# Row-maxima split moved from VectorE to POOL, batch loop written out, slots rearranged

## The diff under test

POOL does the split in place of VectorE, and splits the maximum itself and not its negative; the identity matrix of the transpose has -1 on its diagonal. The loop is replaced by all 35 steps written out. In the tables of slots the maxima transposes move (groups 1 and 3 earlier), as do some of the value and query/key projections, feed-forward units, spreads, reciprocals, the additions of b2, the gathers, the first norm, the store and the residual copy. The statistics of the second norm start one slot sooner after the output projection.

```diff
-V_SLOT = {4: 0, 8: 1}
-QK_SLOT = {9: 0, 11: 1, 18: 2, 21: 3}
-MAX_SLOT = {7: 1, 15: 2, 25: 3, 35: 4}
+V_SLOT = {4: 0, 7: 1}
+QK_SLOT = {9: 0, 11: 1, 18: 2, 22: 3}
+MAX_SLOT = {5: 1, 15: 2, 24: 3, 35: 4}
 SPLIT_LAG, MAX_OUT_LAG = -2, 1
...
-INV_SLOT = {6: 1, 26: 0}
-INV_OUT_SLOT = {7: 1, 26: 0}
-NORM_SLOT = {11: 1, 31: 0}
-SPREAD_SLOT = {11: 0, 12: 1, 21: 2, 28: 3}
-STAT2_LAG, NORM2_LAG = 2, 4
-B2_SLOT = {27: 0, 29: 1}
+INV_SLOT = {5: 1, 24: 0}
+INV_OUT_SLOT = {5: 1, 29: 0}
+NORM_SLOT = {11: 1, 34: 0}
+SPREAD_SLOT = {11: 0, 12: 1, 22: 2, 26: 3}
+STAT2_LAG, NORM2_LAG = 1, 4
+B2_SLOT = {24: 0, 30: 1}
...
-GATHER_SLOT = {16: 0, 17: 1, 18: 2, 25: 3}
-LN1_STAT_SLOT = {28: 0, 33: 1}
-LN1_SLOT = {35: (0, 1), 36: (2, 3)}
+GATHER_SLOT = {16: 0, 17: 1, 23: 2, 24: 3}
+LN1_STAT_SLOT = {31: 0, 32: 1}
+LN1_SLOT = {35: (0, 1), 37: (2, 3)}
...
         def schedule(eng, iteration):
 
-            for t in (-1, 0, 1):
-                iteration(t, t % 2)
-            with eng.Fori(2, NB - 3, 2) as t:
-                iteration(Batch(t), 0)
-                iteration(Batch(t, 1), 1)
-            for t in (NB - 2, NB - 1, NB, NB + 1):
+            for t in range(-1, NB + 2):
                 iteration(t, t % 2)
...
-            pool.affine_select(out=ident16[:], in_=ident16[:], compare_op=ALU.not_equal, fill=1.0, base=0,
+            pool.affine_select(out=ident16[:], in_=ident16[:], compare_op=ALU.not_equal, fill=-1.0, base=0,
...
+            def max_split(b, g):
+
+                wait(pool, m_mm, 4, b if g else b - 1, g if g else 4)
+                pool.wait_ge(s_max, upto(b, 40, UNITS * g + UNITS))
+                src = row_max[:, g % 2, :]
+                pool.tensor_copy(m_cols[:, 0, :], src).then_inc(m_step, 1)
+                pool.wait_ge(m_step, upto(b, 16, 4 * g + 1))
+                pool.tensor_tensor(m_rest[:], src, m_cols[:, 0, :], ALU.subtract).then_inc(m_step, 1)
+                pool.wait_ge(m_step, upto(b, 16, 4 * g + 2))
+                pool.tensor_copy(m_cols[:, 1, :], m_rest[:]).then_inc(m_step, 1)
+                pool.wait_ge(m_step, upto(b, 16, 4 * g + 3))
+                pool.tensor_tensor(m_cols[:, 2, :], m_rest[:], m_cols[:, 1, :], ALU.subtract).then_inc(m_step, 1)
...
+                    if slot - SPLIT_LAG in MAX_SLOT:
+                        g = MAX_SLOT[slot - SPLIT_LAG]
+                        mb = t if g < 4 else t + 1
+                        if present(mb):
+                            max_split(mb, g % 4)
                     if present(t):
                         zero_future(t, slot)
...
-                dve.tensor_scalar(m_cols[:, 0, :], src, -1.0, None, ALU.mult).then_inc(m_step, 1)
...
-                dve.scalar_tensor_tensor(out=m_rest[:], in0=src, scalar=-1.0, in1=m_cols[:, 0, :],
-                                         op0=ALU.mult, op1=ALU.subtract).then_inc(m_step, 1)
...
-                dve.tensor_copy(m_cols[:, 1, :], m_rest[:]).then_inc(m_step, 1)
...
-                dve.tensor_tensor(m_cols[:, 2, :], m_rest[:], m_cols[:, 1, :], ALU.subtract).then_inc(m_step, 1)
...
                     max_unit(t, par, slot)
```

More of the change, by code:

```diff
@@ L120 @@
 PROJ_SLOT = {13: 0, 14: 1}
-X2T_SLOT = {19: 0, 20: 1}
-F1_SLOT = {21: 0, 23: 1, 25: 2, 27: 3, 28: 4, 32: 5, 34: 6, 37: 7}
-F2_SLOT = {3: 7, 24: 0, 27: 1, 28: 2, 33: 3, 35: 4, 37: 5, 39: 6}
+X2T_SLOT = {18: 0, 20: 1}
+F1_SLOT = {21: 0, 23: 1, 25: 2, 26: 3, 28: 4, 33: 5, 34: 6, 37: 7}
+F2_SLOT = {3: 7, 24: 0, 26: 1, 29: 2, 33: 3, 35: 4, 38: 5, 39: 6}
 Y_OUT_AT = 2
-INV_SLOT = {6: 1, 26: 0}
-INV_OUT_SLOT = {7: 1, 26: 0}
-NORM_SLOT = {11: 1, 31: 0}
-SPREAD_SLOT = {11: 0, 12: 1, 21: 2, 28: 3}
-STAT2_LAG, NORM2_LAG = 2, 4
-B2_SLOT = {27: 0, 29: 1}
-OUT_ADD_SLOT = {3: 1, 33: 0}
-STORE_SLOT = 3
-RESIDUAL_SLOT = 10
-GATHER_SLOT = {16: 0, 17: 1, 18: 2, 25: 3}
-LN1_STAT_SLOT = {28: 0, 33: 1}
-LN1_SLOT = {35: (0, 1), 36: (2, 3)}
+INV_SLOT = {5: 1, 24: 0}
[4 more added lines that the diff above has]
+B2_SLOT = {24: 0, 30: 1}
+OUT_ADD_SLOT = {3: 1, 33: 0}
+STORE_SLOT = 4
+RESIDUAL_SLOT = 9
+GATHER_SLOT = {16: 0, 17: 1, 23: 2, 24: 3}
+LN1_STAT_SLOT = {31: 0, 32: 1}
+LN1_SLOT = {35: (0, 1), 37: (2, 3)}
 OUT_BANK_GROUPS = (1, 2)
@@ L620, in normalise @@
                                       rstd[:, which, j:j + 1], ALU.subtract, ALU.mult).then_inc(done, 1)
[L622 to L629, removed]
-                dve.tensor_scalar(m_cols[:, 0, :], src, -1.0, None, ALU.mult).then_inc(m_step, 1)
-                dve.wait_ge(m_step, upto(b, 16, 4 * g + 1))
-                dve.scalar_tensor_tensor(out=m_rest[:], in0=src, scalar=-1.0, in1=m_cols[:, 0, :],
-                                         op0=ALU.mult, op1=ALU.subtract).then_inc(m_step, 1)
-                dve.wait_ge(m_step, upto(b, 16, 4 * g + 2))
-                dve.tensor_copy(m_cols[:, 1, :], m_rest[:]).then_inc(m_step, 1)
-                dve.wait_ge(m_step, upto(b, 16, 4 * g + 3))
-                dve.tensor_tensor(m_cols[:, 2, :], m_rest[:], m_cols[:, 1, :], ALU.subtract).then_inc(m_step, 1)
             def y_reciprocal(b, c):
@@ L667, in iteration @@
                                           ALU.add).then_inc(res_add, 1)
[L668 to L672, removed]
                     max_unit(t, par, slot)
```

## The computation

```python
h = jnp.take(weight, idx, axis=0)                    # 32 x 512 x 256, table of 50257 rows
# attention, 16 heads of 16, causal, with an ALiBi bias
qkv = layernorm(h) @ W_attn.T
scores = q @ k.T * D**-0.5 + slopes * (pos_k - pos_q)   # -inf where pos_k > pos_q
h = h + (softmax(scores) @ v) @ W_proj.T
# feed-forward with ternary weights
Wq = clip(round(W / (mean(abs(W)) + 1e-5)), -1, 1)
h = h + relu(layernorm(h) @ Wq1.T + b1) @ Wq2.T + b2
```

## Where the time went without the edit

| | |
|---|---|
| time, median of 3 (lowest to highest) | 2258.69 us (2254.09 to 2260.74) |
| the profiled execution | 2261.39 us, span 2259.6 us |
| PE (TensorE) busy | 2049.8 us, 91% |
| DVE (VectorE) busy | 1705.0 us, 75% |
| ACT (ScalarE) busy | 1387.5 us, 61% |
| POOL (GpSimd) busy | 1316.4 us, 58% |
| chain that ended last, by engine | PE 57%, DVE 13%, issue 10%, SPq 7%, POOL 6% |
| the four split operations on DVE, mean each (128 times) | 396, 314, 286, 297 ns; 165.5 us in all |

### Its profile

How to read it: one execution, slowest core, us unless ns; L and a number is a source line. 1 busy time by engine, 2 the same in 40 slices (tenths; PEclk the granted TensorE clock), 3 DMA queues, 4 the chain that set the end, 5 groups by cost and what they waited for, 6 DMA issues and landing times.

```text
span 2259.6 us, 60344 instructions
## 1 busy us (share of the span) xinstructions
PE 2049.8 (91%) x16562; PEld 1421.0 (63%) x16562; DVE 1705.0 (75%) x5864; ACT 1387.5 (61%) x2753; POOL 1316.4 (58%) x2189
## 2 busy tenths in 40 slices
PE   2689998999899999999999999999989989999986
PEld 2346666666666666666667666666666656666655
DVE  5678887868788777877878778787878878787761
ACT  0356665666666566666657666666666656676663
POOL 2246665656666565665656666565666556566553
PEclk9899999999999999999999999999999999999998
DMA  3233333322333232333333233332323323233310
GB/s 94 80 84 89 95 106 84 94 73 85 93 106 98 80 96 74 92 94 100 89 86 85 81 94 106 87 97 79 85 81 106 103 77 94 74 92 94 96 41 26
DMA packets 190312, 197.18 MB, mean 87 GB/s; under 512 B 44058, under 2 KB 165018, under 8 KB 189850
## 3 DMA queue, kind: packets, MB, share of 16 engines
q1 hardware_dynamic: 183764, 175.81, 27.5%
q0 software_dynamic: 6144, 16.79, 2.7%
HBM read 37.85 MB, written 17.83 MB: 25 GB/s over the span
## 4 chain that ended last, share of the span: by engine, by line
PE 57%; DVE 13%; issue 10%; SPq 7%; POOL 6%; ACT 4%; DMA 3%; DVEq 0%; POOLq 0%; ACTq 0%
PE pv_bank L882 11%; PE st_bank L841 9%; PE s_bank L864 8%; PE acc_bank L970 8%; PE ffn_bank L950 8%; SPq L315 6%; PE front_bank L899 5%; DVE s_bank L598 5%; PE front_bank L909 4%; PE front_bank L890 2%; POOL h_lo L445 2%; DVE xn L619 2%; DMA q_aug<-m_parts 2%; POOL prob L432 1%; DVE m_rest L632 1%
## 5 line engine op out<-in xcount | busy, mean ns | idle before, releaser
L598 DVE CUSTOM_DVE_ANT_0 s_bank<-s_bank,mask 128x512 f32<-128x512 f32 (+3 forms) x2048 | 963.5, 513 | 211.5 <-PE s_bank L864 203.7
L520 ACT ACTIVATE prob<-st_bank 128x512 f32<-128x512 f32 x1280 | 739.0, 597 | 299.0 <-PE st_bank L841 288.8
L432 POOL TENSOR_SCALAR_AFFINE_SELECT prob<-prob 128x256 f32<-128x256 f32 (+1 forms) x1280 | 453.4, 364 | 564.9 <-ACT prob L520 561.1
L841 PE MATMUL st_bank<-q_aug,k_aug 112*128 112x128 bf16 (+3 forms) x3584 | 514.9, 249 | 52.3 <-issue 35.0
L864 PE MATMUL s_bank<-k_aug,q_aug 102*128 102x512 bf16 (+3 forms) x2048 | 501.7, 307 | 66.1 <-DVE row_max L598 61.0
L841 PEld LDWEIGHTS st_bank<-q_aug,k_aug 112*128 112x128 bf16 (+1 forms) x3584 | 234.6, 99 | 283.6 <-issue 128.0
L445 POOL TENSOR_TENSOR h_lo<-h_full,h_hi 128x512 fp32r<-128x512 f32 x256 | 328.4, 1283 | 124.3 <-ACT h_hi L576 123.3
L882 PE MATMUL pv_bank<-prob,v_aug 128*32 128x512 f32 (+3 forms) x4096 | 367.3, 455 | 6.2 <-POOL prob L432 5.6
L950 PE MATMUL ffn_bank<-x2T_hi,w1T 128*128 128x256 f32 x1024 | 283.3, 309 | 2.7 <-ACT h_full L572 2.0
L598 DVE DVE_READ_ACCUMULATOR2_ANT row_max<- 128x1 f32 x2048 | 284.9, 139 | 0.7
L572 ACT ACTIVATE h_full<-ffn_bank,b_col 128x256 f32<-128x256 f32 x512 | 215.4, 474 | 106.6 <-PE ffn_bank L950 104.7
(11 more groups left out here) (113 smaller groups left out, 2916.3 us busy)
## 6 DMA issues: line engine op xcount, KB each, us to landing
q_aug<-parts SPq DMA_DIRECT2D x384, 128.0 KB, 2.5
k_aug<-parts SPq DMA_DIRECT2D x384, 128.0 KB, 2.4
res<-emb SPq DMA_DIRECT2D x32, 512.0 KB, 5.0
yT<-y_raw SPq DMA_DIRECT2D x128, 128.0 KB
inv_denom<-inv_scratch SPq DMA_DIRECT2D x64, 256.0 KB
out<-res SPq DMA_DIRECT2D x32, 512.0 KB, 3.0
emb<-table,ids POOLq DMA_INDIRECT x128, 2.9
q_aug<-m_parts SPq DMA_DIRECT2D x128, 12.0 KB
```

What stands on the lines that cost most here:

```text
L432: pool.affine_select(out=v, in_=v, compare_op=ALU.is_ge, fill=0.0, base=0, pattern=pat, channel_multiplier=-1).then_inc(zero_done, 1)
L520: act.activation(prob[:, m, :], st_bank[n % 2][:], ACT.Exp).then_inc(exp_done, 1)
L598: ins = dve.tensor_tensor_reduce(bank_cols, bank_cols, mask[:, T - w:T], 1.0, MASKED, ALU.add, ALU.max, row_max[:, g % 2, GH * h + qb:GH * ...
L841: ins = pe.matmul(st_bank[n % 2][:, col + a - q0:col + z - q0], k_aug[0:rows, par, GH * g + h, q0:q0 + P], q_aug[0:rows, par, GH * g + h, ...
```

## A guess before measuring

The kernel was taken as close to TensorE-bound (94% busy), each batch in a closed circle where score matmuls wait for VectorE's row maximum. 2258.7 - 55 (loop) - 35 (split) = about 2168 us, range 2120 to 2215.

## Measured

Faster: a run takes 6.5% less time than it did.

The kernel took 2109.29 us (median of 4 runs, 2106.83 to 2110.41), beside 2256.39 us for the kernel before on the same chip: a ratio of 0.935, 95% interval 0.9321 to 0.938. The profiled execution has a span of 2105.1 us.

What follows compares the result with a forecast made beforehand.

Steps and rivals of the forecast that it cites:

- The moved gathers, norm and additions of b2 shift waits around; I give them 0.: In the tables of slots: the moved gathers, norm and additions of b2 only shift waits around, priced at 0 us.
- The loop at 55 us: At the two-batch loop: writing it out removes 13 returns and their unnamed waits (35.0 us), worth 55 us.
- A part is given back: At the loop's returns: of 88 us for 13, some is already given back, as VectorE catches up during the stall.
- The split at 35 us: Row-maxima split moved from VectorE to POOL: about half of TensorE's 61.0 us for row maxima and a little more, 35 us.
- The rival, POOL holding its work for the maxima,: POOL holds its split for the maxima, masking reaches value matmuls late: 2 us more per batch, 2320 us; chance of slower 0.06.

## Review

### Why the prediction was too small

The direction was right and the time, 2168 us, was 59 us too high. Of the gain of 147 us, the loop written out brought 64 us, the moved slots some 70 us, and the split 12 to 18 us. So the moved slots, which the prediction had priced at nothing, are the largest part of the outcome and the main cause of the miss. With the loop written out and the split on VectorE, the old slots took 2196.6 us and the new ones 2127.0 us: 70 us. With the split on POOL, the old slots took 2220.7 us and the new ones 2109.3 us: 111 us (108 us by the ratios).

- **"The moved gathers, norm and additions of b2 shift waits around; I give them 0."** This is the step that failed. From the kernel after, putting back only the slots of the two norms and the gathers cost 52.6 us, putting back the transposes, projections, feed-forward units and the rest cost 73.2 us (47 and 70 us by the ratios to the kernel before of each series), and putting back the first half's softmax division cost 4 us, within the noise. They don't add up to 111 exactly, because they act together: on the old tables, the new slots of the second norm and the gathers gave 0, and those of the first norm with the division lost 44 us (37 us by the ratios).
- **What the slots do** is shown where the split is on POOL. POOL runs its stream in order, and short operations that others wait for (the split, 0.83 us; the reciprocal root for the norms, 1.3 us) stood behind long ones of 1.2 to 1.3 us, some of which waited themselves for a DMA or for ScalarE. With all old slots TensorE waited 77.9 us for the split, with the feed-forward unit and the projection's subtraction in front of the split again 47.2 us, and in the kernel after 2.1 us. With the norms' slots put back VectorE stood 71.3 us for the root, and 34.6 of TensorE's 41.4 us for row maxima came within 4 us after such a wait.
- **What the slots do with the split on VectorE,** the 70 us, is traced only in part. TensorE's idle time fell by 36 us, with 18 us less for row maxima and 9 us less for the maxima's DMA, and its busy time by 28 us at the same number of matmuls; which of the slots did that is open. VectorE's wait for the roots fell from 53.0 to 0.6 us, but it alone does not explain the gain: with the slots of the first norm and the division moved on the old tables it fell to 9.0 us, and the kernel became slower.
- **The loop at 55 us** was near: written out alone it gave 63.6 us. But the mechanism was only half right. Twelve of 13 returns taken away, with the counts still in registers, gave 30.3 us, 2.5 us per return. The single step across a return that was read was 6.8 us longer than the next; over all 13, cut at the same transposes, the difference is 4.7 us (69.4 and 64.7 us). A part is given back, as the prediction had it: TensorE waited 61.0 us for row maxima with 13 returns and 80.3 us with one. Nearly all of the other 33.3 us comes from the loop's form without any return: a step in the loop body took 65.4 us and the same step written out 64.2 us, and 1.2 us for each of 28 steps is 34 us.
- **The split at 35 us** was too large, and its sign depends on the slots: 18 us gained with the new ones (2127.0 to 2109.3 us; 12 us by the ratios), 24 us lost with the old ones (2196.6 to 2220.7 us). With the new slots TensorE's waits for row maxima fell by 30 us, close to what had been forecast, but 14 us came back as waits for the DMA that carries the maxima. POOL does the four operations in 0.83 us, so their price was not the point; where they stand in POOL's stream was.
- **The rival, POOL holding its work for the maxima,** was right in its direction for the old slots: there the split on POOL is a loss. It came through TensorE's transposes, which waited 77.9 us for the split, and not through the late masking that had been named: the value matmuls waited 3.5 us for it.

How the prediction could have seen it: only TensorE's waits were read. The 51.5 us that VectorE stood for POOL's roots were in VectorE's own waits, and the tables in the diff moved both sides of just that wait, so nothing in the rows supported a price of 0. The price itself could not be read off that wait: with all old slots and the split on POOL it was 82.9 us, and TensorE waited only 8.7 us for row maxima. TensorE's 61.0 us for row maxima fell by 3 us when the loop was written out, to 39.7 us with the new slots added, and to 9.6 us with the split on POOL.

### What to carry to other kernels

A change to a table of slots is not noise beside a change to code: read for each engine what it waits for, follow TensorE's wait back to the engine that makes its producer wait, and look at what stands in front of the short operations in that engine's stream. A small operation may be moved to a less busy engine only with the place where it will stand; the same move cost 24 us in one order and gained 12 to 18 us in another. Slots found together are best tested by putting groups back from the whole, since a group taken alone can make a wait of its own; a group put back can do so too, as the root behind the division's product shows, so look in the trace whether its wait is one that the old tables had.

### What the runs showed of the hardware

A return of the two-batch loop makes its step 4.7 us longer than the next one on average (69.4 and 64.7 us from one maxima transpose to the same a batch later), where TensorE's visible wait there is 2.7 us. In the end it costs only 2.5 us, as twelve of them taken away showed (30.3 us). TensorE's stretch at one return of the kernel before (window, length; busy us and counts of PE, PEld, DVE, ACT, POOL; granted clock; DMA share; GB/s):

```profile
1015.00:1020.00 5.00, 1.63 (x12) 1.36 (x13) 2.44 (x13) 0.00 (x0) 0.76 (x2) 0.89 0.04 11
1020.00:1023.00 3.00, 3.00 (x22) 1.16 (x20) 0.87 (x4) 0.60 (x1) 0.29 (x1) 0.50 0.04 8
...
1026.00:1029.00 3.00, 3.00 (x28) 2.75 (x25) 2.32 (x8) 2.11 (x4) 0.33 (x2) 1.00 0.00 0
```

TensorE was busy for 1.63 of the 5 us around the return. Behind it the granted clock was 0.50, the lower of its two levels (1.2 GHz), and by 1026 us it was full again (2.4 GHz); in the kernel after it is 1.00 on average between 400 and 2000 us, before 0.98. The Trainium skill ("TensorE: Matmul & The Clock Gate", Part 1) describes these two levels and the lower one after idleness; the trace agrees, with 0.50 behind the stall.

The 13 unnamed waits, 35.0 us in all and 3.3 us at the longest, stand at the returns. The profile's instruction queue q14 moved 249 packets in the kernel before, six of them between 1015 and 1021 us, around the return shown; it moved 196 with one return and 121 written out. The Trainium skill ("Runtime: NRT & Kernel Launch", Instruction fetch mechanics) says that instruction prefetch is sequential and that a taken branch out of what is loaded must fetch first, one reason to unroll. The trace agrees in that the waits vanish with the returns and the packets become fewer; that TensorE waits there for the fetch, no run here shows.

On VectorE the split's operations were lengthened beside POOL's long ones. One of the four in the kernel before (shortest, middle and longest duration in ns):

```profile
L632 DVE SCALAR_TENSOR_TENSOR m_rest<-row_max,m_cols x128: 174/176/1236, 83.3 to 2184.7; 128x16 f32<-128x16 f32 x128
```

The middle durations are 174 to 176 ns for all four, 0.70 us together, and the means add up to 1.29 us. Most of the difference comes from 81 of the 512 operations that took over 400 ns, and 80 of these ran beside a POOL operation of over 1.1 us. That POOL holds them up is inferred from this overlap; no run here tested it.
